# Edge network: the destination lookup as one 192-column product for each chunk, its three parts summed by a tensor_reduce ahead of the add

## Chip and metric

One core of a Trainium2 chip. The metric is the device time of one execution in microseconds. Before the change it is 5301.43 us, the median of 3 runs (5300.5 to 5303.69).

## The reference

Four graph layers, each added to the node features `x` (6250 nodes, 64 wide), over 200000 edges sorted by destination. The change lies in the last one, L3, whose messages come from a small network on every edge:

```python
src, dst = (edge_index[0], edge_index[1])
x = jnp.concatenate([node_features[src], node_features[dst], edge_features], axis=-1)
h = jax.nn.relu(x @ W1.T + b1)
messages = h @ W2.T + b2
agg = jax.ops.segment_sum(messages, dst, num_segments=node_features.shape[0])
```

A gated update (GRU) of the nodes follows. The destinations are drawn as 6250 times the square of a uniform number, so low nodes have many edges and high ones few.

## The kernel before

Nodes lie in 49 tiles of 128, edges in chunks of 128, six chunks to a group (`GC = 6`), 261 groups (`NG`). `W1` is split: the products with node features are made once for each node. The part for sources goes to DRAM (`ptable`, 64 f32 for each node); the part for destinations stays on chip as `qsp`, three bf16 parts of 64 columns whose sum is the f32 value. For each edge the kernel then adds three things: the source's row, gathered from `ptable`; the destination's row, looked up in the tile by a product with a 0/1 matrix; and the edge features times their block of `W1` (`w_e3`, f32).

The work goes by visits: a visit is one group with one tile. A group that straddles a tile's edge is visited once for each tile, so there are 309 visits (`NV`). Four buffers (`DEEP = 4`, index `m`) hold a visit's data. The engines, each in the order of visits:

- GpSimd (POOL), L699: one indirect DMA for each chunk gathers 128 rows of `ptable` into `grow`, a ring of 8 groups. It waits for a free group at L697 (`s_free`).
- SyncE (SP), `group`: waits until the group four back is done (`s_done`), frees a slot (`s_free`), waits for the landing of its own group and tells it (`s_land`).
- ScalarE (ACT), `visit`: the relu (L908), then two transfers for the visit four ahead: the destination numbers broadcast to all partitions (L900, `s_db`) and the edge features (L901, `s_et`).
- TensorE (PE), `visit`: `new` for visit m+2 makes the edge features' product (L962) and the lookups (L966) in one PSUM bank of four (`bank_z`), and signals `s_z`; `seg` (L974) sums visit m's messages by destination into `ps_d`.
- VectorE (DVE), `visit`: the add of PSUM and gathered rows (L1381, signals `s_y` to ACT), the masks by destination for the next visit (L1350), relative destinations (L1354), after the relu the two subtractions that split its result into bf16 parts (L1392, L1400), the sum of an earlier visit's parts (L1364) added to its tile (L1369), and `turned` (L1359), the 0/1 matrix `onehotT` of the visit three ahead, which lets PE go on (`s_ohT`).

The order on each engine is the program's own; there is no planner. `link` and `s_v` are waits of DVE on its own earlier results.

Of the kernel before, what the change touches and what calls it, by code (L numbers as in the profile page):

```python
# [22 lines left out]
P = 128  # L23
N = 6250
E = 200000
H = 64
# [9 lines left out]
GC = 6  # L36
# [5 lines left out]
DEEP = 4  # L42
# [49 lines left out]
def gnn(nc, D, out):  # L92
    with ExitStack() as ctx:
# [3 lines left out]
        def ps(name, shape):  # L97
            return ctx.enter_context(nc.psum_tensor(name, shape, f32))
# [196 lines left out]
        rest0 = late_part3(TB, H)  # L295
        rest1 = late_part3(TB, H)

        ps_acc = ps("ps_acc", [P, 512])
        ps_zz = ps("ps_zz", [P, 2, 512])
        ps_z = [ps_zz[:, 0, :], ps_zz[:, 1, :]]  # L300
        ps_g_odd = ps_zz[:, :, :].rearrange("p b (c f) -> p (b c) f", f=256)
        ps_t = ps("ps_t", [P, 512])
        ps_a = ps("ps_a", [P, 512])
        ps_g = ps("ps_g", [P, TB, 256])
        ps_d = ps_g[:, :, :].rearrange("p (b c) f -> p b (c f)", b=2)
        ps_pq = ps_acc[:, :].rearrange("p (n f) -> p n f", f=2 * H)
        ps_m = ps("ps_m", [P, 512])
        bank_z = [ps_z[0], ps_z[1], ps_t, ps_a]
        bank_w = [ps_z[0], ps_z[1], ps_t, ps_a]
        bank_c = [ps_t, ps_a, ps_m]  # L310

# [607 lines left out]
        def _(pe):  # L919
# [33 lines left out]
            def edge_net():  # L953

                def new(t, m):
                    z = bank_z[m]
                    pe.wait_ge(s_ohT, 1)
                    pe.sem_inc(s_ohT, -1)
                    pe.wait_ge(s_et[m], 16)
                    pe.sem_inc(s_et[m], -16)  # L960
                    for b in range(TH):
                        pe.matmul(z[:, b * 2 * H:(b + 1) * 2 * H], e32t[:, m, b * P:(b + 1) * P], W["w_e3"][:, :],  # L962
                                  start=b == 0, stop=False)
                    for j in range(GC):
                        for p in range(3):
                            last = pe.matmul(z[:, j * H:(j + 1) * H], onehotT[:, m, j * P:(j + 1) * P],  # L966
                                             qsp[:, ds(t, 1), p * H:(p + 1) * H], start=False, stop=j == GC - 1 and p == 2)
                    last.then_inc(s_z, 1)

                def seg(m):  # L970
                    pe.wait_ge(s_rl, 1)
                    pe.sem_inc(s_rl, -1)
                    for j in range(GC):
                        last = pe.matmul(ps_d[:, m % 2, 0:3 * H], masks[:, m, :, j], msg_h[:, m, j, :, :],  # L974
                                         start=j == 0, stop=j == GC - 1)
                    last.then_inc(s_sg, 1)

                def visit(n, m, t):
                    if n is None or n + 2 < NV:
                        new(t, (m + 2) % DEEP)  # L980
                    seg(m)

                new(0, 0)
                t1 = pe.value_load(visit_tab[0:1, 0:1, 3, 3:4].rearrange("o b w -> o (b w)"), min_val=0, max_val=NT - 1)
                new(t1, 1)
                all_visits(pe, 2, 3, visit)

# [288 lines left out]
        def _(v):  # L1276
# [70 lines left out]
            def edge_net():  # L1347
# [8 lines left out]
                def turned(m):  # L1356
                    v.wait_ge(s_db[m], 16)
                    v.sem_inc(s_db[m], -16)
                    v.tensor_scalar(onehotT[:, m, :], dst_rows[:, m, :], pcol[:, 0:1], None, ALU.is_equal).then_inc(s_ohT, 1)  # L1359

                def summed(m):
# [9 lines left out]
                def visit(n, m, g1, c2, t2, before):  # L1371

                    def has(k):
                        return n is None or 0 <= n + k < NV
# [2 lines left out]
                                           skip_runtime_bounds_check_because="the remainder of a group's number")  # L1377
                    v.wait_ge(s_z, 1)
                    v.sem_inc(s_z, -1)  # L1379
                    v.wait_ge(s_land, v.snap(g1 & 511))  # L1380
                    v.tensor_tensor(msg[:, m, :, 2, :], bank_z[m][:, 0:GC * H].rearrange("p (j f) -> p j f", f=H),  # L1381
                                    grow[:, ds(q, 1), :, :].rearrange("p r j f -> p (r j) f"), ALU.add).then_inc(s_y, 1)
                    links = 1
                    if has(1):
                        mask((m + 1) % DEEP, (m + 1) % 2)
                    if has(2):
                        relative(c2, t2, m % 2).then_inc(s_v, 1)
                        links += 1
                    v.wait_ge(s_r1, 1)
                    v.sem_inc(s_r1, -1)  # L1390
                    v.sem_inc(s_done, 1)
                    v.tensor_tensor(msg[:, m, :, 1, :], msg[:, m, :, 0, :], msg_h[:, m, :, 0, :], ALU.subtract).then_inc(s_v, 1)  # L1392
                    if has(-2):
                        summed(m).then_inc(s_v, 1)
                        links += 1
                    if has(-3):
                        links += 1
                    v.wait_ge(s_v, links)
                    v.sem_inc(s_v, -links)
                    v.tensor_tensor(msg[:, m, :, 2, :], msg[:, m, :, 1, :], msg_h[:, m, :, 1, :], ALU.subtract).then_inc(s_rl, 1)  # L1400
                    if has(-2):
                        total(before, m).then_inc(s_v, 1)
                    if has(3):
                        turned((m + 3) % DEEP)

                v.memset(pair[:, :, 0:H], 0.0)
                t1 = v.value_load(visit_tab[0:1, 0:1, 3, 3:4].rearrange("o b w -> o (b w)"), min_val=0, max_val=NT - 1)
# [1 line left out]
                link(v.tensor_copy(drel[:, 0, :], dst_s[:, 0:GC]))  # L1409
                mask(0, 0)  # L1410
                link(relative(c1, t1, 1))
                for m in range(DEEP - 1):
                    turned(m)
                all_visits(v, 0, 4, visit)
                v.wait_ge(s_v, 1)
# [635 lines left out]
```

## Time and profile before

| | |
|---|---|
| median of 3 runs | 5301.43 us |
| span of the profiled execution | 5916.3 us |
| PE busy | 3703.7 us, 63%, 30524 matmuls |
| PE weight loads busy | 2704.7 us, 46%, 30525 |
| DVE busy | 2600.4 us, 44% |
| ACT busy | 1103.0 us, 19% |
| POOL busy | 2097.8 us, 35% |
| q0, the queue of the gathers | 51680 packets, 51.82 MB, 5.1% of the DMA engines |

The span belongs to one execution under the profiler; the median to executions without it, and it is the lower by 614.9 us. A busy share is an average over stages: the edge network is only the last long one. In the costliest groups a line such as L699 stands with its count, its busy time, the mean of one in ns, and the idle time of the engine just ahead of it with what ended most of it; "issue" is time for which the profile shows no wait.

### The profile page before, as it was taken

How to read it: one execution, taken by the hardware profiler on the slowest of the kernel's cores; microseconds unless marked ns; L12 is line 12 of the kernel's file. 1: busy time of each engine (PE TensorE's matmuls, PEld its weight loads, DVE VectorE, ACT ScalarE, POOL GpSimd, SP SyncE). 2: the span in 40 equal slices, each digit the busy share in tenths (PEclk: the TensorE clock that was granted, in tenths of full speed). 3: DMA queues.
4: the chain of work that ended last, by engine and by line, in shares of the span. 5: the costliest groups of instructions: out<-in, count | busy, mean ns of one | idle time of the engine just before them, and what ended most of it. 6: DMA issues, size and time to landing. Idle time of an engine off the chain costs nothing. (4 is left out here: it accounts for less than half of the span.)

```text
span 5916.3 us, 110306 instructions
## 1 busy us (share of the span) xinstructions
PE 3703.7 (63%) x30524; PEld 2704.7 (46%) x30525; DVE 2600.4 (44%) x7102; ACT 1103.0 (19%) x2165; POOL 2097.8 (35%) x2644
## 2 busy tenths in 40 slices
PE   3454276767776979899897344444454555555457
PEld 3443022222223979898896233333333444434346
DVE  5445676666655543312323233333333333333335
ACT  1222023455664012100011000000000000000002
POOL 4554500000000021111112666656656555665550
PEclk5555698888766999999998555555555555555557
DMA  2000000000112514354443122222222222222221
GB/s 118 0 0 0 3 17 28 28 39 39 45 50 97 199 62 153 136 174 159 170 162 97 42 51 54 53 52 56 55 55 55 56 60 57 59 59 56 54 58 29
DMA packets 173664, 404.77 MB, mean 68 GB/s; under 512 B 47902, under 2 KB 109481, under 8 KB 172809
## 3 DMA queue, kind: packets, MB, share of 16 engines
q1 hardware_dynamic: 52409, 259.35, 12.3%
q10 hardware_dynamic: 69360, 91.59, 5.7%
q0 software_dynamic: 51680, 51.82, 5.1%
q14 instruction: 185, 1.52, 0.1%
q8 instruction: 30, 0.49, 0.0%
HBM read 359.52 MB, written 43.07 MB: 68 GB/s over the span
## 5 line engine op out<-in xcount | busy, mean ns | idle before, releaser
L699 POOL DMA_INDIRECT scr<-ptable,src_i x1566 | 1531.2, 978 | 1023.8 <-POOLq L697 564.3
L668 POOL COPY late<-late 128x256 f32<-128x256 f32 (+1 forms) x65 | 26.0, 400 | 2271.4 <-POOLq L666 2271.4
L974 PE MATMUL ps_g<-arena 128*128 128x192 bf16 x1854 | 408.3, 352 | 449.6 <-issue 442.4
L1041 PE MATMUL ps_zz<-scr,arena 128*128 128x192 bf16 x7203 | 611.2, 247 | 65.7 <-PEq L1039 65.7
L1041 PEld LDWEIGHTS ps_zz<-scr,arena 128*128 128x128 fp8e4 x7203 | 600.1, 98 | 75.5 <-issue 73.5
L908 ACT ACTIVATE arena<-arena 128x384 f32<-128x384 f32 x309 | 161.6, 523 | 2433.5 <-ACTq L907 2008.2
L1644 DVE TENSOR_TENSOR stat_w<-arena 128x196 int32 x1350 | 480.2, 356 | 6.1 <-issue 6.1
L974 PEld LDWEIGHTS ps_g<-arena 128*128 128x128 bf16 x1854 | 235.3, 139 | 498.7 <-issue 489.3
L962 PE MATMUL ps_zz<-sb_w_e,arena 64*128 64x128 f32 x930 | 277.6, 430 | 271.7 <-issue 264.4
L1149 PE MATMUL ps_zz<-stat_w,cand 128*128 128x392 fp8e4 x784 | 249.0, 408 | 291.1 <-PEq L1147 287.5
L1041 PE MATMUL ps_zz<-arena 128*128 128x192 bf16 x4802 | 405.8, 247 | 25.3 <-PEq L1039 25.3
L1041 PEld LDWEIGHTS ps_zz<-arena 128*128 128x128 fp8e4 x4802 | 399.7, 98 | 29.4 <-issue 27.9
L962 PEld LDWEIGHTS ps_zz<-sb_w_e,arena 64*128 64x128 f32 x930 | 220.3, 311 | 333.7 <-issue 333.5
L1381 DVE TENSOR_TENSOR arena<-ps_zz,scr 128x384 f32<-128x384 f32 x155 | 86.3, 557 | 602.6 <-DVEq L1379 473.5
L966 PE MATMUL ps_zz<-arena 128*128 (+1 forms) x2790 | 213.5, 238 | 193.5 <-issue 193.2
L1364 DVE TENSOR_REDUCE red<-ps_g 128x64 f32<-128x192 f32 x309 | 109.0, 353 | 486.4 <-DVEq L1363 230.6
L1495 DVE TENSOR_REDUCE arena<-ps_zz 128x64 f32<-128x192 f32 x196 | 70.1, 358 | 563.6 <-DVEq L1493 563.0
L966 PEld LDWEIGHTS ps_zz<-arena 128*128 128x128 bf16 x2790 | 163.4, 127 | 267.3 <-issue 266.4
L1800 DVE TENSOR_TENSOR stat_w<-dst_s,itiles 128x768 bf16<-128x768 int16 x310 | 193.9, 649 | 173.7 <-DVEq L1797 164.5
L823 ACT ACTIVATE arena<-ps_zz 128x392 fp8e4<-128x392 f32 x392 | 192.4, 495 | 333.2 <-ACTq L822 327.3
L962 PE MATMUL ps_t<-sb_w_e,arena 64*128 64x128 f32 x462 | 140.6, 428 | 181.4 <-issue 180.5
L1642 DVE TENSOR_TENSOR scr<-scr,late 128x256 bf16<-128x256 f16 x566 | 165.6, 293 | 161.8 <-issue 116.7
(399 smaller groups left out, 5905.6 us busy)
## 6 DMA issues: line engine op xcount, KB each, us to landing
arena<-a_dram SPq DMA_DIRECT2D x245, 784.0 KB, 4.3
arena<-low_dram ACTq DMA_DIRECT2D x309, 192.0 KB
a_dram<-arena SPq DMA_DIRECT2D x49, 784.0 KB, 3.3
arena<-in_e32g ACTq DMA_DIRECT2D x309, 96.0 KB
scr<-ptable,src_i POOLq DMA_INDIRECT x1566
arena<-in_e16p SPq DMA_DIRECT2D x1, 13387.5 KB, 35.0
x<-in_x_nm SPq DMA_DIRECT2D x1, 1664.0 KB, 8.5
out_nm<-x SPq DMA_DIRECT2D x1, 1664.0 KB
```

Of the source, the lines that this page charges most:

```text
L699: pool.indirect_dma_start(grow[:, g % RING, j, :], None, ptable, bass.IndirectOffsetOnAxis(ap=src_i[:, g * GC + j:g * GC + j + 1], axis=0) ...
L823: act.activation(amat[b][:, :, w * DW:(w + 1) * DW], bank_w[w % GF][:, 0:WC].rearrange("p (s d) -> p s d", d=DW), ACT.Copy, scale=1.0 / SC ...
L908: act.activation(msg[:, m, :, 0, :], msg[:, m, :, 2, :], ACT.Relu).then_inc(s_r1, 1)
L962: pe.matmul(z[:, b * 2 * H:(b + 1) * 2 * H], e32t[:, m, b * P:(b + 1) * P], W["w_e3"][:, :], start=b == 0, stop=False)
L966: last = pe.matmul(z[:, j * H:(j + 1) * H], onehotT[:, m, j * P:(j + 1) * P], qsp[:, ds(t, 1), p * H:(p + 1) * H], start=False, stop=j == ...
L974: last = pe.matmul(ps_d[:, m % 2, 0:3 * H], masks[:, m, :, j], msg_h[:, m, j, :, :], start=j == 0, stop=j == GC - 1)
L1041: last = pe.matmul(ps_z[b % 2][:, 0:3 * H], amat[b][:, i, :], hsp[k % 2][:, i, :], start=(i == 0), stop=(i == NT - 1))
L1149: m = pe.matmul(bank_w[i][:, 0:WC], oh_lo[u][:, :, j], oh_hi[:, u, j, :], start=u < GF and j == 0, stop=False)
L1364: return v.tensor_reduce(red[:, m % 2, :], ps_d[:, m % 2, 0:3 * H].rearrange("p (k f) -> p f k", k=3), AX, ALU.add)
L1642: v.tensor_tensor(oh_lo[u], iota_w[:, k, :, :], key_pairs[:, ds(c + b * CHP, 1), :].broadcast_to([P, P, GW]), ALU.is_equal)
L1644: v.tensor_tensor(oh_hi_i[:, u, :, :, :], src_hot[:, ds(c, GW), :].unsqueeze(3).broadcast_to([P, GW, NT, 2]), dst_word[:, ds(c, GW), :].un ...
L1800: v.tensor_tensor(otile[:, b, :, :], dst_s[:, ds(c + b * SC, SC)].unsqueeze(1).broadcast_to([P, P, SC]), itiles[:, :, :], ALU.is_equal).th ...
```

## The change

Each chunk's lookup becomes one product with all 192 columns of `qsp`, six instead of eighteen in a visit. The three parts then lie side by side in PSUM, so a visit takes three banks instead of one: `ps_front` and `ps_back`, used in turn, take the place of the four `bank_z`. The edge features' product comes after the lookups and is added to the first of the three parts. On DVE a tensor_reduce sums the three parts into `msg`, and the gathered rows are added afterwards, from SBUF. The wait for the rows (`s_land`) stands behind the reduce, the masks and the relative destinations. `turned` moves up to the place behind the add, serves the visit two ahead instead of three, and now waits for the edge features (`s_et`) too, which PE did before. The names `ps_zz`, `ps_t`, `ps_a`, `ps_m`, `ps_acc` become views of the two new tensors.

```diff
@@ -295,17 +295,19 @@
         rest0 = late_part3(TB, H)
         rest1 = late_part3(TB, H)
 
-        ps_acc = ps("ps_acc", [P, 512])
-        ps_zz = ps("ps_zz", [P, 2, 512])
+        ps_front = ps("ps_front", [P, 3, 512])
+        ps_back = ps("ps_back", [P, 3, 512])
+        ps_zz = ps_front[:, 0:2, :]
+        ps_t = ps_front[:, 2, :]
+        ps_a = ps_back[:, 0, :]
+        ps_m = ps_back[:, 1, :]
+        ps_acc = ps_back[:, 2, :]
         ps_z = [ps_zz[:, 0, :], ps_zz[:, 1, :]]
         ps_g_odd = ps_zz[:, :, :].rearrange("p b (c f) -> p (b c) f", f=256)
-        ps_t = ps("ps_t", [P, 512])
-        ps_a = ps("ps_a", [P, 512])
         ps_g = ps("ps_g", [P, TB, 256])
         ps_d = ps_g[:, :, :].rearrange("p (b c) f -> p b (c f)", b=2)
         ps_pq = ps_acc[:, :].rearrange("p (n f) -> p n f", f=2 * H)
-        ps_m = ps("ps_m", [P, 512])
-        bank_z = [ps_z[0], ps_z[1], ps_t, ps_a]
+        edge_z = [z[:, :, 0:2 * 3 * H].rearrange("p b (c k f) -> p b c k f", c=2, k=3) for z in (ps_front, ps_back)]
         bank_w = [ps_z[0], ps_z[1], ps_t, ps_a]
         bank_c = [ps_t, ps_a, ps_m]
 
@@ -953,18 +955,15 @@
             def edge_net():
 
                 def new(t, m):
-                    z = bank_z[m]
+                    z = (ps_front, ps_back)[m % 2]
                     pe.wait_ge(s_ohT, 1)
                     pe.sem_inc(s_ohT, -1)
-                    pe.wait_ge(s_et[m], 16)
-                    pe.sem_inc(s_et[m], -16)
+                    for j in range(GC):
+                        pe.matmul(z[:, j // 2, j % 2 * 3 * H:(j % 2 + 1) * 3 * H], onehotT[:, m, j * P:(j + 1) * P],
+                                  qsp[:, ds(t, 1), :], start=j % 2 == 0, stop=False)
                     for b in range(TH):
-                        pe.matmul(z[:, b * 2 * H:(b + 1) * 2 * H], e32t[:, m, b * P:(b + 1) * P], W["w_e3"][:, :],
-                                  start=b == 0, stop=False)
-                    for j in range(GC):
-                        for p in range(3):
-                            last = pe.matmul(z[:, j * H:(j + 1) * H], onehotT[:, m, j * P:(j + 1) * P],
-                                             qsp[:, ds(t, 1), p * H:(p + 1) * H], start=False, stop=j == GC - 1 and p == 2)
+                        last = pe.matmul(edge_z[m % 2][:, b, :, 0, :], e32t[:, m, b * P:(b + 1) * P],
+                                         W["w_e3"][:, :].rearrange("p (c f) -> p c f", f=H), start=False, stop=True)
                     last.then_inc(s_z, 1)
 
                 def seg(m):
@@ -1356,6 +1355,8 @@
                 def turned(m):
                     v.wait_ge(s_db[m], 16)
                     v.sem_inc(s_db[m], -16)
+                    v.wait_ge(s_et[m], 16)
+                    v.sem_inc(s_et[m], -16)
                     v.tensor_scalar(onehotT[:, m, :], dst_rows[:, m, :], pcol[:, 0:1], None, ALU.is_equal).then_inc(s_ohT, 1)
 
                 def summed(m):
@@ -1377,31 +1378,38 @@
                                            skip_runtime_bounds_check_because="the remainder of a group's number")
                     v.wait_ge(s_z, 1)
                     v.sem_inc(s_z, -1)
-                    v.wait_ge(s_land, v.snap(g1 & 511))
-                    v.tensor_tensor(msg[:, m, :, 2, :], bank_z[m][:, 0:GC * H].rearrange("p (j f) -> p j f", f=H),
-                                    grow[:, ds(q, 1), :, :].rearrange("p r j f -> p (r j) f"), ALU.add).then_inc(s_y, 1)
-                    links = 1
+                    whole = (ps_front, ps_back)[m % 2][:, :, 0:2 * 3 * H].rearrange("p b (c k f) -> p b c f k", c=2, k=3)
+                    sums = msg[:, m, :, 2, :].rearrange("p (b c) f -> p b c f", c=2)
+
+                    def linked(links):
+                        v.wait_ge(s_v, links)
+                        v.sem_inc(s_v, -links)
+
+                    links = 2 if has(-3) else 1
+                    v.tensor_reduce(sums, whole, AX, ALU.add).then_inc(s_v, 1)
                     if has(1):
                         mask((m + 1) % DEEP, (m + 1) % 2)
                     if has(2):
                         relative(c2, t2, m % 2).then_inc(s_v, 1)
                         links += 1
+                    linked(links)
+                    v.wait_ge(s_land, v.snap(g1 & 511))
+                    v.tensor_tensor(sums, sums, grow[:, ds(q, 1), :, :].rearrange("p r (b c) f -> p (r b) c f", c=2),
+                                    ALU.add).then_inc(s_y, 1)
+                    if has(2):
+                        turned((m + 2) % DEEP)
                     v.wait_ge(s_r1, 1)
                     v.sem_inc(s_r1, -1)
                     v.sem_inc(s_done, 1)
                     v.tensor_tensor(msg[:, m, :, 1, :], msg[:, m, :, 0, :], msg_h[:, m, :, 0, :], ALU.subtract).then_inc(s_v, 1)
+                    links = 1
                     if has(-2):
                         summed(m).then_inc(s_v, 1)
                         links += 1
-                    if has(-3):
-                        links += 1
-                    v.wait_ge(s_v, links)
-                    v.sem_inc(s_v, -links)
+                    linked(links)
                     v.tensor_tensor(msg[:, m, :, 2, :], msg[:, m, :, 1, :], msg_h[:, m, :, 1, :], ALU.subtract).then_inc(s_rl, 1)
                     if has(-2):
                         total(before, m).then_inc(s_v, 1)
-                    if has(3):
-                        turned((m + 3) % DEEP)
 
                 v.memset(pair[:, :, 0:H], 0.0)
                 t1 = v.value_load(visit_tab[0:1, 0:1, 3, 3:4].rearrange("o b w -> o (b w)"), min_val=0, max_val=NT - 1)
@@ -1409,7 +1417,7 @@
                 link(v.tensor_copy(drel[:, 0, :], dst_s[:, 0:GC]))
                 mask(0, 0)
                 link(relative(c1, t1, 1))
-                for m in range(DEEP - 1):
+                for m in range(2):
                     turned(m)
                 all_visits(v, 0, 4, visit)
                 v.wait_ge(s_v, 1)
```

## Rows read from the trace of the kernel before

**Rows 1.** The page: span, and the span in 40 slices of 148 us
```profile
span 5916.3 us, 110306 instructions
...
POOL 4554500000000021111112666656656555665550
```

**Rows 2.** Sums by window, the edge network: busy us (instructions) of each engine, clock, DMA
```profile
3250.00:5830.00 2580.00, 1282.83 (x9202) 971.92 (x9203) 932.83 (x2463) 163.16 (x311) 1517.02 (x1552) 0.50 0.24 55
```

**Rows 3.** The page, costliest groups: busy us, mean ns, idle before
```profile
L699 POOL DMA_INDIRECT scr<-ptable,src_i x1566 | 1531.2, 978 | 1023.8 <-POOLq L697 564.3
```

**Rows 4.** Waits, whole span: us in total, times, longest
```profile
POOL scr L699 <- POOLq L697: 564.3, 97, 11.6
...
POOL scr L699 <- issue: 459.4, 1469, 6.1
```

**Rows 5.** Timeline, PE and POOL: start us, us, engine, instruction, idle before
```profile
4502.15 0.95 POOL L699 DMA_INDIRECT scr<-ptable,src_i  x1 [0.30 <-issue]
4503.07 0.37 PE L962 MATMUL ps_t<-sb_w_e,arena 64*128 64x128 f32 x1 [2.47 <-issue]
...
4504.48 0.37 PE L962 MATMUL ps_t<-sb_w_e,arena 64*128 64x128 f32 x1 [1.05 <-issue]
...
4514.53 1.15 PE L974 MATMUL ps_g<-arena 128*128 128x192 bf16 x6
...
4515.61 1.65 PE L962 MATMUL ps_a<-sb_w_e,arena 64*128 64x128 f32 x6
...
4516.32 0.95 POOL L699 DMA_INDIRECT scr<-ptable,src_i  x1 [5.49 <-POOLq L697]
...
4517.19 1.14 PE L966 MATMUL ps_a<-arena 128*128 x18
...
4518.14 1.15 PE L974 MATMUL ps_g<-arena 128*128 128x192 bf16 x6
```

**Rows 6.** Timeline, last gather and last sum
```profile
5780.90 0.95 POOL L699 DMA_INDIRECT scr<-ptable,src_i  x1 [0.30 <-issue]
...
5822.34 0.23 DVE L1369 TENSOR_TENSOR arena<-arena,red 128x64 f32 x1 [0.25 <-DVEq L1281]
```

**Rows 7.** Timeline, DVE, one visit and the start of the next
```profile
4514.15 0.56 DVE L1381 TENSOR_TENSOR arena<-ps_zz,scr 128x384 f32<-128x384 f32 x1 [8.72 <-DVEq L1379]
...
4514.63 0.55 DVE L1350 TENSOR_TENSOR arena<-drel,itiles 128x768 bf16<-128x768 int16 x1
...
4515.09 0.23 DVE L1354 TENSOR_SCALAR drel<-dst_s,tbase 128x6 int16 x1
...
4515.60 0.56 DVE L1392 TENSOR_TENSOR arena<-arena 128x384 f32<-128x384 f32 x1 [0.28 <-DVEq L1390]
...
4516.07 0.35 DVE L1364 TENSOR_REDUCE red<-ps_g 128x64 f32<-128x192 f32 x1
...
4516.57 0.56 DVE L1400 TENSOR_TENSOR arena<-arena 128x384 f32<-128x384 f32 x1
...
4517.18 0.41 DVE L1359 TENSOR_SCALAR arena<-arena,pcol 128x768 bf16<-128x768 bf16 x1
...
4517.51 0.55 DVE L1381 TENSOR_TENSOR arena<-ps_t,scr 128x384 f32<-128x384 f32 x1
```

**Rows 8.** DVE groups by shape: busy us, mean ns, idle before
```profile
L1364 DVE TENSOR_REDUCE red<-ps_g 128x64 f32<-128x192 f32 x309 | 109.0, 353 | 486.4 <-DVEq L1363 230.6 <-remote 128.8 <-issue 70.9
...
L1664 DVE TENSOR_REDUCE mm<-arena 128x13 f32<-128x1664 int32 x1 | 1.9, 1876 | 0.0
```

**Rows 9.** Timeline, gathers with DVE instructions beside them
```profile
4518.84 0.95 POOL L699 DMA_INDIRECT scr<-ptable,src_i  x1 [0.30 <-issue]
4518.95 0.56 DVE L1392 TENSOR_TENSOR arena<-arena 128x384 f32<-128x384 f32 x1 [0.27 <-issue]
...
4520.10 1.20 POOL L699 DMA_INDIRECT scr<-ptable,src_i  x1 [0.30 <-issue]
...
4520.53 0.41 DVE L1359 TENSOR_SCALAR arena<-arena,pcol 128x768 bf16<-128x768 bf16 x1
```

## Prediction

> **What bounds the kernel now.** I read the slices first: the change touches only the edge network, which is the last long stretch, from slice 22 on, where POOL is busy in every slice until the last [rows 1]. The sums by window give that stretch: in 2580 us PE is busy 50%, VectorE (DVE) 36%, POOL 59%, with the TensorE clock granted at 0.50, its lower level of 1.2 GHz [rows 2]. Nobody is full, so the question is who waits for whom.
>
> POOL issues 1566 gathers of 978 ns each [rows 3], with 0.30 us of issue behind each: 1531.2 + 459.4 = 1990.6 us of work that can't be shortened by anything else in the kernel. The rest of its time, 564.3 us in 97 pieces, it waits at L697 for a free group of rows [rows 4], that is, for DVE's visits. DVE in turn waits for PE. And PE waits for nothing that the profile shows: at 4503 us its products start 1.4 us apart with "issue" in front of them, while POOL issues gathers; at 4514, behind a stretch in which POOL stood still for 5.49 us, the same products run back to back [rows 5]. So the profiled execution is held back by PE instructions that are slow while POOL gathers.
>
> The reader must now set the profile against the time. The profiled span is 5916.3 us, the median of the runs 5301.4: 615 us less. If the timed runs lack PE's stalls, POOL doesn't wait (564 us less) and the pile of visits at the end goes as well: the last gather ends at 5781.85, the last sum at 5822.57, 41 us in which DVE works off about nine visits where one or two would be left, some 30 us [rows 6]. 5916.3 - 564.3 - 30 = 5322, within 0.4% of 5301. So I take the timed stage to be POOL's issue of gathers and nothing else, 7.63 us for each of the 261 groups (1990.6 / 261), 6.44 us for each of the 309 visits. A check from the other side: outside the stage the profile has 5916.3 - 2555 (busy + issue + waits) - 41 = 3320 us, which leaves 5301 - 3320 = 1981 us for it, against POOL's 1991.
>
> In the Trainium skill, Runtime: NRT & Kernel Launch, the section on the preamble and postamble gives 6.2 us as a gap between a profile's total and the reported time that is the same for every kernel. By that rule these runs would take about 5910 us and PE's stalls would be the kernel's own. The measured median is 615 us lower, so the trace disagrees.
>
> **The change on PE.** Unstalled, a visit is 6 half products of edge features 1.65 us, 18 lookups 1.14 us, 6 sums by destination 1.15 us; with gaps 3.61 us from one to the next [rows 5]. The 18 lookups of 64 columns become 6 of 192: 1152 columns either way, and six products of 192 columns are what the sums by destination are: 1.15 us. Saving 0 us in PE's own time; 30 products with their loads become 18, 60 instructions 36. The order of the two kinds in a bank costs nothing. PE stays at 3.6 us in a visit of 6.44.
>
> **The change on DVE.** Added: a reduce of 1152 elements from PSUM. By the reduces of 192 (353 ns) and of 1664 elements (1876 ns) [rows 8] an element costs (1876 - 353) / 1472 = 1.035 ns, so it takes 353 + 960 x 1.035 = 1347 ns; below by the elements alone 1.19 us, above by the larger row's whole price 1.88 us. I take 1.35, the line through the rows. The add then reads SBUF twice; L1392 does, in 0.56 us, as long as the old add.
>
> The visit as it stands runs 3.36 us start to start: add 0.48, mask 0.46, relative 0.51 with the wait for ScalarE's relu, then 0.47, 0.50, 0.61 to `turned`, and 0.33 for that [rows 7]. After the change: reduce 1.27 (1.35 less the 0.08 by which starts overlap), mask 0.46, relative with its link 0.3; then the add, and 1.45 from its start to L1392 as now (4515.60 - 4514.15), in which `turned` (0.41) takes the place of mask and relative; then 0.47, 0.50 and 0.68 for the last subtraction and the sum. Sum 5.13 us, 1.77 more, 547 us over 309 visits. All of it lies under POOL: 5.13 against 6.44. The reduce, mask and relative now stand ahead of the wait for the rows, so for the first visit of a group they run in DVE's idle time and what follows the landing is as long as before. Were the cover gone, the price would be those 547 us.
>
> Where is the cover thinnest? Each of the 49 tiles adds a visit for the group that it shares, and tiles shrink towards the end, since destinations are 6250 times a square: the last full tile has 200000 x (sqrt(6144/6250) - sqrt(6016/6250)) = 2068 edges, 2.7 groups, so 1.37 visits a group and 5.13 x 1.37 = 7.0 us against 7.63. Still under; two visits in one group lag 2.6 us and the next single one makes that good, and the ring lets POOL run about four groups ahead. The last group's rows find its reduce already done: end +0 to 3 us.
>
> **Waits that move.** Two sets of banks instead of four: PE's product for visit m+2 goes into the banks that DVE reads in visit m, so it waits until `turned` behind that read. From there PE needs 2.8 us and then does the sums by destination of m, 1.15; DVE wants the first in 5.13 + 2.2 = 7.3 us at the earliest. Covered. Queued behind `turned`'s new wait (the edge features' transfer) are DVE's two subtractions and sums, and behind them PE and s_done; but ScalarE issues that transfer two visits ahead, 10 us or more, where the old order gave one visit for the destination rows and no wait shows there. 0 us.
>
> **The one touch on POOL.** `turned` (L1359) can lengthen a gather: the gather at 4520.10 took 1.20 us with L1359 beside it from 4520.53, its neighbour 0.95 [rows 9]. The mean of 978 against 955 ns says this costs 23 ns x 1566 = 36 us now. The change moves `turned` from 3.03 us behind the add's start to 0.48 behind it. The gathers are 1.26 us apart, so against POOL's beat that is 3.03 - 2 x 1.26 = 0.51 before and 0.48 after: nearly the same place, hence 0 us. Bounds: no gather touched -36, all 309 touched 309 x 0.25 - 36 = +41.
>
> The Trainium skill's SBUF — State Buffer, section "SBUF: two separate sides", speaks against the change: it gives the port pair that DVE shares with GpSimd as a whole-instruction lock also to a DVE instruction with two SBUF inputs, against GpSimd work that reads SBUF, and the add becomes one. The row: L1392, two SBUF inputs, lies from 4518.95 on wholly in the gather at 4518.84, which took 0.95 [rows 9]. The trace doesn't bear the rule out for gathers.
>
> **Sum.** 0 (PE) + 0 (DVE, covered) + 0 (`turned`) + 0 to 3, of which I take 1 (end): 5301.4 + 1, 5302 us.
>
> **The rivals.** (A) The timed runs do have PE stalls, hidden in my sum because other parts of the kernel are also quicker without a profile. If those 3320 us are 5% quicker, 166 us, POOL waits that long, and 24 of 60 PE instructions less give back 40%, 66 us: 5235. At the profile's full size it would be 564 x 0.4 = 226 us, 5075, but then the median would lie near the span. For it: the stalls are no fault of any wait; against: the two sums above. Chance 0.15. (B) `turned` meets the gathers otherwise than before. To the faster side -36, 5265, chance 0.08; to the slower side +41, 5342, chance 0.12. (C) DVE becomes the limit in the last tiles. That needs over 7.63 / 1.37 = 5.57 us a visit; at the upper bound of the reduce a visit takes 5.66, 7.75 a group, 0.12 us over for some 40 groups, +5 us, and +14 if the gathers are 3% quicker without a profile: about 5315. Chance 0.07. (D) The add holds the gathers as `turned` does: 309 x 0.25 = 77 us, 5379. Against it the row above; chance 0.03.
>
> **The numbers.** Forecast 0.55. 0.2% is 10.6 us, about what a measurement of this kernel can tell from none. Faster 0.15 + 0.08 = 0.23, same 0.55, slower 0.12 + 0.07 + 0.03 = 0.22. The likeliest case's own range is 5292 to 5312. The range to hold 8 in 10 takes in both sides of B and C and A's smaller half: 5255 to 5345.
>
> **What the profile after would show.** POOL: 1566 gathers at 0.97 to 0.99 us, issue about 460 us. PE: 36 matmul and load instructions a visit. If stalls go by the instruction, POOL's wait at L697 falls from 564 towards 340 us and the profiled span to about 5690 us, while the timed median stays: the clearest sign of my reading. DVE: a reduce at 1.35 us, mostly in front of an idle wait. I am wrong if the median moves with the span (A), if the gathers' mean leaves 978 ns by more than 10 (B, D), or if DVE shows no idle time ahead of the add in the last tiles (C).

## The result, and the profile after

The changed kernel takes 5352.6 us (median of 4 runs, 5350.5 to 5357.4) against 5302.6 us before in the same job: ratio 1.0095, 95% interval [1.0083, 1.0107]. It is 50 us slower.

The page of the changed kernel: span, POOL in 40 slices of 134 us, the gathers in the costliest groups.

```profile
span 5348.7 us, 102892 instructions
...
POOL 4555510000000001111111127777777777777771
...
L701 POOL DMA_INDIRECT scr<-ptable,src_i x1566 | 1564.3, 999 | 481.7 <-issue 398.2
```

The waits, over the whole span, and the sums of the edge network's window (columns as in [rows 2]):

```profile
POOL scr L701 <- issue: 398.2, 1307, 0.3
...
DVE arena L1397 <- SPq L570: 346.1, 168, 5.4
...
POOL scr L701 <- POOLq L699: 83.4, 259, 4.8
```

```profile
3200.00:5240.00 2040.00, 1169.94 (x5530) 874.65 (x5530) 1341.20 (x2760) 160.51 (x307) 1562.38 (x1564) 0.50 0.30 69
```

The span is 5348.7 us, 568 less than before [rows 1], and now agrees with the timed median. POOL's wait of 564 us [rows 4] is gone: of the 83.4 us at L699, 259 x 0.305 = 79 are the 0.3 us that stand behind every gather, so the 1566 gathers run from the first to the last without a stop. That is the bound I had inferred, now seen. But the gathers take 1564.3 us where a floor of 0.955 us each, the time of a gather with nothing in its way [rows 5], would give 1495.5: 69 us over. The order of work on DVE in that stage, with the gathers beside it:

```profile
4300.33 0.56 DVE L1397 TENSOR_TENSOR arena<-arena,scr 128x384 f32<-128x384 f32 x1 [0.81 <-SPq L570]
4300.51 1.21 POOL L701 DMA_INDIRECT scr<-ptable,src_i  x1 [0.30 <-issue]
4300.81 0.41 DVE L1360 TENSOR_SCALAR arena<-arena,pcol 128x768 bf16<-128x768 bf16 x1
...
4301.78 0.56 DVE L1404 TENSOR_TENSOR arena<-arena 128x384 f32<-128x384 f32 x1 [0.56 <-DVEq L1402]
4302.02 1.14 POOL L701 DMA_INDIRECT scr<-ptable,src_i  x1 [0.31 <-issue]
...
4303.36 1.35 DVE L1389 TENSOR_REDUCE arena<-ps_back 128x384 f32<-128x1152 f32 x1
4303.47 0.96 POOL L701 DMA_INDIRECT scr<-ptable,src_i  x1 [0.30 <-issue]
...
4304.63 0.55 DVE L1349 TENSOR_TENSOR arena<-drel,itiles 128x768 bf16<-128x768 int16 x1
4304.73 1.27 POOL L701 DMA_INDIRECT scr<-ptable,src_i  x1 [0.30 <-issue]
```

Three of the four gathers that start here are long, and in front of each long one a DVE instruction is already running: the add (4300.33, ends 4300.89), the first subtraction (4301.78, ends 4302.34), the mask (4304.63, ends 4305.18). The gather of 4303.47, with the reduce running, is not: 0.96. The pieces of DVE by shape in the stage, and the stage's last gather and last sum:

```profile
L1389 DVE TENSOR_REDUCE arena<-ps_front 128x384 f32<-128x1152 f32 x154 | 208.3, 1353 | 101.3 <-DVEq L1380 100.4 <-PE ps_back L965 0.9
...
L1360 DVE TENSOR_SCALAR arena<-arena,pcol 128x768 bf16<-128x768 bf16 x307 | 142.3, 463 | 0.0
```

```profile
5237.73 0.95 POOL L701 DMA_INDIRECT scr<-ptable,src_i  x1 [0.30 <-issue]
...
5254.96 0.23 DVE L1370 TENSOR_TENSOR arena<-arena,red 128x64 f32 x1 [0.25 <-DVEq L1280]
```

The reduce costs 1.35 us as predicted. `turned` (L1360) takes 463 ns in the mean where 0.41 us stood in [rows 7]: DVE too is held beside gathers. The end lag is 5255.2 - 5238.7 = 16.5 us instead of 41 [rows 6].

### The profile page after: what moved, and what is told of

It is laid out like the page before. It is cut to its first block and busy times, and to the rows that moved or that the text cites. A ratio compares the mean times of both kernels' runs of the same rounds, so it can differ in the third digit from the quotient of the medians.

```text
span 5348.7 us, 102892 instructions
## 1 busy us (share of the span) xinstructions
PE 3580.5 (67%) x26816; PEld 2605.2 (49%) x26817; DVE 3011.9 (56%) x7411; ACT 1101.7 (21%) x2165; POOL 2127.0 (40%) x2644
## 5 line engine op out<-in xcount | busy, mean ns | idle before, releaser
L701 POOL DMA_INDIRECT scr<-ptable,src_i x1566 | 1564.3, 999 | 481.7 <-issue 398.2
L1040 PE MATMUL ps_front<-scr,arena 128*128 128x192 bf16 x7203 | 611.4, 247 | 65.7 <-PEq L1038 65.7
L1040 PEld LDWEIGHTS ps_front<-scr,arena 128*128 128x128 fp8e4 x7203 | 600.3, 98 | 75.3 <-issue 73.5
L962 PE MATMUL ps_front<-arena 128*128 (+1 forms) x930 | 176.6, 363 | 467.0 <-PEq L960 467.0
L962 PE MATMUL ps_back<-arena 128*128 x924 | 175.5, 363 | 410.1 <-PEq L960 410.1
L1148 PE MATMUL ps_front<-stat_w,cand 128*128 128x392 fp8e4 x784 | 244.7, 402 | 291.2 <-PEq L1146 289.9
L1040 PE MATMUL ps_front<-arena 128*128 128x192 bf16 x4802 | 405.9, 247 | 25.2 <-PEq L1038 25.2
L1040 PEld LDWEIGHTS ps_front<-arena 128*128 128x128 fp8e4 x4802 | 399.7, 98 | 29.3 <-issue 27.8
L825 ACT ACTIVATE arena<-ps_front 128x392 fp8e4<-128x392 f32 x588 | 288.5, 495 | 440.7 <-ACTq L824 431.9
L1148 PE MATMUL ps_front<-stat_w,scr 128*128 128x392 fp8e4 x874 | 245.1, 368 | 94.3 <-PEq L1146 91.0
L1389 DVE TENSOR_REDUCE arena<-ps_front 128x384 f32<-128x1152 f32 x155 | 209.7, 1353 | 102.1 <-DVEq L1380 101.1
```

The lines of the kernel that those rows point to most:

```text
L701: pool.indirect_dma_start(grow[:, g % RING, j, :], None, ptable, bass.IndirectOffsetOnAxis(ap=src_i[:, g * GC + j:g * GC + j + 1], axis=0) ...
L825: act.activation(amat[b][:, :, w * DW:(w + 1) * DW], bank_w[w % GF][:, 0:WC].rearrange("p (s d) -> p s d", d=DW), ACT.Copy, scale=1.0 / SC ...
L962: pe.matmul(z[:, j // 2, j % 2 * 3 * H:(j % 2 + 1) * 3 * H], onehotT[:, m, j * P:(j + 1) * P], qsp[:, ds(t, 1), :], start=j % 2 == 0, stop ...
L1040: last = pe.matmul(ps_z[b % 2][:, 0:3 * H], amat[b][:, i, :], hsp[k % 2][:, i, :], start=(i == 0), stop=(i == NT - 1))
L1148: m = pe.matmul(bank_w[i][:, 0:WC], oh_lo[u][:, :, j], oh_hi[:, u, j, :], start=u < GF and j == 0, stop=False)
L1389: v.tensor_reduce(sums, whole, AX, ALU.add).then_inc(s_v, 1)
```

## The experiments

The theory that the two profiles suggest: POOL sets the time, and the 50 us are gathers that DVE's instructions lengthen, at first thought the tensor_scalar ones (theory of the gathers, or of the beat). The rivals: DVE's longer visit costs them (DVE's work); any instruction with two SBUF inputs holds a gather, so the add does (rival D); and, for the bound itself, PE's instructions cost time outside the profiler too (rival A). The "theory of two SBUF inputs" of the expectations is rival D, "the floor" is 0.955 us for each gather. Ratios are to the kernel before on the same chip. The gather is L699 in kernels made from before, L701 or L702 in the others.

**1. One lookup part instead of three, in the kernel before.** It leaves out two thirds of the destination lookup; DVE, ACT and POOL keep the old order.

```diff
-                        for p in range(3):
+                        for p in range(1):
```

> The kernel before with one of the three lookup parts left out (6 lookups of 64 columns instead of 18; part of the computation is left out). PE then has as few instructions as after the change, while DVE, ACT and POOL keep the order of before. If the timed stage is POOL's issue of gathers alone, the time stays at 5302 us within 8, while the profiled span falls by more than 500 us to about 5300 and POOL's waits nearly vanish; the profile then shows how the gathers are met by DVE in the timed kernel before, and their mean should be 0.965 to 0.975 us (15 to 30 us over a floor of 0.955 each). If PE's instructions cost time outside the profiler too, the time falls by 20 us or more.

5303.4 us, ratio 1.0002 [0.9993, 1.0012]. Page and waits:

```profile
span 5305.1 us, 102274 instructions
...
L699 POOL DMA_INDIRECT scr<-ptable,src_i x1566 | 1518.8, 970 | 481.7 <-issue 398.6
```

```profile
DVE arena L1381 <- SPq L568: 928.8, 261, 9.7
...
POOL scr L699 <- issue: 398.6, 1307, 0.3
...
POOL scr L699 <- POOLq L697: 83.2, 259, 4.6
```

12 PE products less in a visit are worth nothing in time, and DVE, not POOL, is the one that waits (929 us for landed rows). Since DVE, ACT and POOL have the order of before and the time is the same, I take this trace for that of the timed kernel before, without the stalls: gathers 1518.8 us, 23 over the floor. The changed kernel's 1564.3 is 45.5 more, of the 50 that it is slower.

**2. `turned` back at the end of the visit, in the changed kernel.** 

```diff
-                    if has(2):
-                        turned((m + 2) % DEEP)
                     v.wait_ge(s_r1, 1)
...
                         total(before, m).then_inc(s_v, 1)
+                    if has(2):
+                        turned((m + 2) % DEEP)
```

> The changed kernel with `turned` back at the end of the visit. If the 50 us come from gathers that DVE's tensor_scalar instructions lengthen, the time moves only as the gathers' mean does: 1566 times the change of the mean from 999 ns, somewhere between 5290 and 5365 us. If the 50 us come from DVE's longer visit, the later matrix makes PE and DVE wait and the time rises above 5360.

5369.0 us, 1.0125 [1.0108, 1.0142]: above 5360, as the theory of DVE's work had it. But the gathers stay at 1565.5 us, so the 16 us more than in the changed kernel are elsewhere: the adds of the last visits start 5.72 us apart (5.38 in the changed kernel) and the last sum ends at 5278.4, 35.5 us behind the last gather (5242.9), 19 more than in the changed kernel (columns as in [rows 7]).

```profile
5254.47 0.56 DVE L1397 TENSOR_TENSOR arena<-arena,scr 128x384 f32<-128x384 f32 x1 [0.39 <-DVEq L1386]
...
5260.19 0.56 DVE L1397 TENSOR_TENSOR arena<-arena,scr 128x384 f32<-128x384 f32 x1 [0.40 <-DVEq L1386]
...
5278.21 0.23 DVE L1370 TENSOR_TENSOR arena<-arena,red 128x64 f32 x1 [0.25 <-DVEq L1280]
```

So a longer visit does cost time here, by the end lag: rival C, in a variant only.

**3. and 4. Two instructions in other forms, in the changed kernel.** `pcol_t` holds the partition's number in bf16 along a row, `tb16` the tiles' first nodes in int16.

```diff
-                    v.tensor_scalar(onehotT[:, m, :], dst_rows[:, m, :], pcol[:, 0:1], None, ALU.is_equal)
+                    v.tensor_tensor(onehotT..., dst_rows..., pcol_t..., ALU.is_equal)
```

> The changed kernel with `turned` as a tensor_tensor against a row of bf16 numbers of the partition instead of a tensor_scalar. Theory of the gathers: no gather beside it is lengthened any more, 25 to 40 us less, 5312 to 5328 us. Theory of two SBUF inputs (the add, now this too, holds the gathers): more gathers lengthened, 5360 or more. Theory of DVE's work: the instruction takes 0.55 instead of 0.41 us or more, so no gain, 5353 or a little above.

5330.3 us, 1.0051 [1.0035, 1.0068]; gathers 1546.0 us. That is 22 us less than the changed kernel, 2 us above the range that the theory of the gathers gave, but not for its reason: in this trace `turned`, now with two SBUF inputs, is running at the start of 139 gathers and lengthens them by 37 us (118 and 19 us in the changed kernel), while the mask's share falls from 38 to 14 us. The form changed where everything behind it lies.

```diff
-                    return v.tensor_scalar(drel[:, n2, :], dst_s[:, ds(c, GC)], tbase[:, ds(t, 1)], None, ALU.subtract)
+                    return v.tensor_tensor(drel[:, n2, :], dst_s[:, ds(c, GC)], tb16[...].broadcast_to([P, GC]), ALU.subtract)
```

> The changed kernel with the relative destinations as a tensor_tensor of int16 instead of a tensor_scalar. Theory of the gathers: the roughly 160 gathers that it and the mask lie beside lose what they have over 0.955 us, if it is this instruction and not the mask: 30 to 45 us less, 5308 to 5322. If it is the mask, no change. Theories of DVE's work and of two SBUF inputs: no change or slower, 5353 or above.

5340.2 us, 1.0074 [1.0057, 1.0091]; gathers 1559.4 us. In this trace the mask still lengthens 160 gathers, by 37 us, exactly as in the changed kernel: it is the mask and not its neighbour, and my picture of only tensor_scalar holding gathers was wrong. The time fell by 12 us, 5 by the gathers. Of the rest the two profiles show 6.2 us ahead of the first gather (it starts at 3191.3 us against 3197.5) and 1.8 us behind the last sum, both outside the stage; why, no run shows.

**5. DVE's new order without the reduce, in the kernel before.**

```diff
+                        mask((m + 1) % DEEP, (m + 1) % 2)
+                        relative(c2, t2, m % 2).then_inc(s_v, 1)
...
                     v.wait_ge(s_land, v.snap(g1 & 511))
...
-                        mask((m + 1) % DEEP, (m + 1) % 2)
-                        relative(c2, t2, m % 2).then_inc(s_v, 1)
+                        turned((m + 3) % DEEP)
...
                         total(before, m).then_inc(s_v, 1)
-                        turned((m + 3) % DEEP)
```

> The kernel before (18 lookups, no reduce) with DVE's order of the change: mask and relative destinations ahead of the wait for the rows, `turned` (still three ahead) right behind the add. It tells the order from the reduce. Theory of the beat: what lengthens a gather is where these instructions fall against POOL's 1.26 us beat, so the order alone can move the time, either way, inside 5279 (no gather lengthened) to 5380; its profile is slowed by PE as that of before is, so only the time counts. If the reduce alone is the cause (it shifts mask and relative by its 1.35 us in every backlogged visit), the time stays within 10 us of 5302; I expect this, since without a reduce the mask runs right behind the previous visit.

5302.5 us, 1.0000 [0.9991, 1.0009]; gathers 1516.0 us. The order alone costs nothing. Its profile was not slowed by PE, with all 18 lookups in it; I had expected that it would be.

**6. The old order with the reduce, in the changed kernel.** 

```diff
                     v.tensor_reduce(sums, whole, AX, ALU.add).then_inc(s_v, 1)
-                        mask((m + 1) % DEEP, (m + 1) % 2)
-                        relative(c2, t2, m % 2).then_inc(s_v, 1)
...
                     v.wait_ge(s_land, v.snap(g1 & 511))
...
                                     ALU.add).then_inc(s_y, 1)
-                        turned((m + 2) % DEEP)
+                        mask((m + 1) % DEEP, (m + 1) % 2)
+                        relative(c2, t2, m % 2).then_inc(s_v, 1)
...
                         total(before, m).then_inc(s_v, 1)
+                        turned((m + 2) % DEEP)
```

> The changed kernel with DVE's old order around the wait: reduce, wait for the rows, add, mask, relative, and `turned` at the end. The first visit of each group then meets the gathers as the kernel before does. Theory of the beat: gathers lengthened by 25 to 40 us in all instead of 69; the end of the stage grows as with `turned` at the end (19 us there); together 5320 to 5345. If DVE's work as such costs the 50 us: 5353 or more, with the gathers' mean still at 999 ns.

5286.1 us, 0.9968 [0.9956, 0.9980]; gathers 1500.0 us, 4.5 over the floor, where I had put 25 to 40. All of the change's PE and DVE work is in it, and it is faster than both kernels. Its timeline:

```profile
4300.88 0.95 POOL L701 DMA_INDIRECT scr<-ptable,src_i  x1 [0.30 <-issue]
4301.03 0.56 DVE L1391 TENSOR_TENSOR arena<-arena,scr 128x384 f32<-128x384 f32 x1 [2.78 <-SPq L570]
4301.51 0.55 DVE L1349 TENSOR_TENSOR arena<-drel,itiles 128x768 bf16<-128x768 int16 x1
...
4302.13 0.95 POOL L701 DMA_INDIRECT scr<-ptable,src_i  x1 [0.30 <-issue]
...
4303.38 0.95 POOL L701 DMA_INDIRECT scr<-ptable,src_i  x1 [0.30 <-issue]
4303.45 0.56 DVE L1407 TENSOR_TENSOR arena<-arena 128x384 f32<-128x384 f32 x1
...
4304.06 0.45 DVE L1360 TENSOR_SCALAR arena<-arena,pcol 128x768 bf16<-128x768 bf16 x1
4304.44 1.34 DVE L1388 TENSOR_REDUCE arena<-ps_back 128x384 f32<-128x1152 f32 x1
4304.64 0.95 POOL L701 DMA_INDIRECT scr<-ptable,src_i  x1 [0.30 <-issue]
```

The add and the mask start inside a gather (0.15 and 0.63 us behind 4300.88) and end before the next begins (the mask at 4302.06); the second subtraction starts 0.07 us behind 4303.38; `turned` fits between. What runs as 4304.64 begins is the reduce. All four gathers are at the floor.

**7. and 8. The mask and `turned` in forms that take 0.95 us each**, in the changed kernel and, by the same edit, in the kernel before. `drel` becomes f32, `turned` compares with `pcol` in f32.

```diff
-        drel = sb("drel", [P, 2, GC], i16)
+        drel = sb("drel", [P, 2, GC])
...
-                    v.tensor_scalar(onehotT[:, m, :], dst_rows[:, m, :], pcol[:, 0:1], None, ALU.is_equal)
+                    v.tensor_tensor(onehotT[:, m, :], dst_rows[:, m, :], pcol[:, 0:1].broadcast_to([P, GC * P]), ALU.is_equal)
```

> The changed kernel with the mask and `turned` in forms that mix f32 and 16-bit operands, so that DVE runs them at one element a cycle, 0.95 us each instead of 0.55 and 0.41. DVE's visit grows by 0.9 us to 6.0. Theory of the beat (only the fast 16-bit forms and the tensor_scalar forms hold a gather): the gathers' mean falls to 955 to 962 ns, that is 55 to 69 us less in the stage, while the visits of the last tiles now exceed POOL's pace and add 10 to 40 us at the end: 5295 to 5335. If any DVE instruction with two SBUF inputs holds a gather, longer ones hold more: above 5370.

5474.7 us, 1.0329 [1.0313, 1.0344]; gathers 1687.9 us.

> The kernel before with the same two plain forms; DVE's visit is 4.3 us, well under POOL's 7.6 for a group. Theory of the beat: the 23 us of lengthened gathers vanish, 5279 to 5285 us, faster than both kernels. If two SBUF inputs are what holds a gather: slower, 5320 or more. If the lengthening of gathers is not what sets the time: 5302.

5442.4 us, 1.0265 [1.0251, 1.0279]; gathers 1657.1 us. I expected a gain and got 162 us over the floor instead of 23:

```profile
4309.88 0.95 DVE L1359 TENSOR_TENSOR arena<-arena,pcol 128x768 bf16<-128x768 bf16 x1
...
4309.98 1.67 POOL L699 DMA_INDIRECT scr<-ptable,src_i  x1 [0.30 <-issue]
...
4314.64 0.56 DVE L1381 TENSOR_TENSOR arena<-ps_zz,scr 128x384 f32<-128x384 f32 x1 [3.82 <-SPq L568]
4315.12 0.95 DVE L1350 TENSOR_TENSOR arena<-drel,itiles 128x768 bf16<-128x768 f32 x1
...
4315.72 1.17 POOL L699 DMA_INDIRECT scr<-ptable,src_i  x1 [0.30 <-issue]
```

The gather of 4309.98 takes 1.67 us, with `turned` running from 0.10 us before it to 4310.83. A fast form is not needed; an instruction that reads SBUF twice holds a gather too, the longer the more. My theory of the fast forms fell here. But length is only part of it: 80 of the 162 us are gathers that the second subtraction holds (274 of them, 48 in experiment 1), an instruction that the edit doesn't touch; it only lies elsewhere.

**9. A useless PSUM copy ahead of the mask, in the changed kernel.**

```diff
                     v.tensor_reduce(sums, whole, AX, ALU.add).then_inc(s_v, 1)
+                    v.tensor_copy(cand_flat[:, 0:P], (ps_front, ps_back)[m % 2][:, 0, 0:P])
```

> The changed kernel with one more instruction on DVE: a copy of 128 columns from the PSUM bank just summed into a spare tile, between the reduce and the mask. It does nothing useful and adds about 0.2 us to each visit, 60 us of DVE work in all. In the changed kernel 160 gathers start while the mask runs and wait for its end, 37 us in all; a mask that starts 0.1 us or more later starts inside the gather instead. Theory of the beat: the kernel with more work is faster, 5315 to 5335 us, and hardly any gather is lengthened by the mask. Theory of DVE's work: slower, 5355 to 5415.

5350.5 us, 1.0086 [1.0070, 1.0101]; gathers 1565.6 us; the mask still holds 169 of them. Neither theory's number. The copy took 0.28 us, 86 us over 309 visits, and cost nothing, which speaks against DVE's work as the cause, but shifting one instruction didn't take it out of the gathers' way: a delay moves everything behind it too, and DVE meets other gathers.

**10. Only mask and relative moved back, behind the add and `turned`.** 

```diff
-                        mask((m + 1) % DEEP, (m + 1) % 2)
-                        relative(c2, t2, m % 2).then_inc(s_v, 1)
...
                         turned((m + 2) % DEEP)
+                        mask((m + 1) % DEEP, (m + 1) % 2)
+                        relative(c2, t2, m % 2).then_inc(s_v, 1)
```

> The changed kernel with only the mask and the relative destinations moved back behind the wait for the rows, after the add and `turned`. Theory of the beat: the 37 us of gathers that the mask lengthens go or shrink, those of `turned` stay (25 us), so the gathers' mean falls to 965 to 980 ns and the time to 5305 to 5330 us. If the order is worth nothing: 5353.

5426.8 us, 1.0230 [1.0215, 1.0246]; gathers 1639.8 us: 97 us above my range, and 74 us slower than the changed kernel where I had expected it faster. It puts the mask and the second subtraction across the start of a gather in most visits:

```profile
4301.23 0.55 DVE L1349 TENSOR_TENSOR arena<-drel,itiles 128x768 bf16<-128x768 int16 x1
...
4301.29 1.32 POOL L701 DMA_INDIRECT scr<-ptable,src_i  x1 [0.30 <-issue]
...
4302.84 0.56 DVE L1409 TENSOR_TENSOR arena<-arena 128x384 f32<-128x384 f32 x1
4302.91 1.31 POOL L701 DMA_INDIRECT scr<-ptable,src_i  x1 [0.30 <-issue]
```

**11. Experiment 6 once more.**

> The changed kernel in DVE's old order once more, with more rounds, since it beat both kernels: 5286 us within 5, ratio to the kernel before 0.995 to 0.999, its gathers' mean 956 to 960 ns, against a floor of 955.

5288.1 us, 0.9965 [0.9951, 0.9978].

```profile
span 5286.3 us, 102892 instructions
...
L701 POOL DMA_INDIRECT scr<-ptable,src_i x1566 | 1502.9, 960 | 481.7 <-issue 398.4
```

The twelve traces without PE's stalls in one table, the median time against the time that the gathers took in the one profiled execution:

| kernel | median us | gathers us | difference |
|---|---|---|---|
| before, one lookup part | 5303.4 | 1518.8 | 3784.6 |
| before, new order | 5302.5 | 1516.0 | 3786.5 |
| before, plain forms | 5442.4 | 1657.1 | 3785.3 |
| changed | 5352.6 | 1564.3 | 3788.3 |
| changed, `turned` last | 5369.0 | 1565.5 | 3803.5 |
| changed, `turned` as tensor_tensor | 5330.3 | 1546.0 | 3784.3 |
| changed, relative as tensor_tensor | 5340.2 | 1559.4 | 3780.8 |
| changed, plain forms | 5474.7 | 1687.9 | 3786.8 |
| changed, shifted mask | 5350.5 | 1565.6 | 3784.9 |
| changed, mask behind the add | 5426.8 | 1639.8 | 3787.0 |
| changed, old order | 5286.1 | 1500.0 | 3786.1 |
| changed, old order again | 5288.1 | 1502.9 | 3785.2 |

Over a range of 189 us the time is the gathers' time plus a constant, within 5 us of 3785; the one exception is the kernel with the end lag.

## Why the prediction was wrong

The range was 5255 to 5345, the forecast no change. Step by step:

**The bound: right.** The timed stage is POOL's issue of gathers. The change took 12 products from a visit, the profiled span went down to the timed median and the time didn't follow; experiment 1 shows the same by itself. Rival A is dead. What was wrong in the bound's sum is that the 1990.6 us "can't be shortened": the gathers' own time is from 1500 to 1688 us in these kernels, by what DVE does beside them.

**PE: right** (0 us). Where I was wrong is why the profile of before shows PE stalled: "if stalls go by the instruction" gave a span of about 5690, and it came to 5348.7. Experiments 5 and 8 have 18 lookups in every visit and spans of 5296.2 and 5440.6 without a stall. What stalls PE in that one profile is open.

**DVE: right in size.** The reduce took 1.35 us; the back-to-back visit 5.38 instead of 5.13 us, still covered. Experiments 6 and 9 show that its work costs nothing. The end lag is 16.5 against 15.2 us in experiment 1, +1.3, as put. (The last full tile has 2076 edges by the formula given, not 2068; still 2.7 groups.)

**The one touch on POOL: wrong, and this is the step that failed.** It put at 0 us what the change does to the gathers; the runs showed +45.5. It had two faults. First, it gave `turned` alone the power to hold a gather, on the row of the gather at 4520.10 that took 1.20 us [rows 9]. The same view has, just ahead of it, the second subtraction, with two SBUF inputs:

```profile
4519.92 0.56 DVE L1400 TENSOR_TENSOR arena<-arena 128x384 f32<-128x384 f32 x1
```

It was running as that gather started; `turned` began 0.43 us inside. So the prediction didn't ask where the mask and the subtractions would fall when the reduce is put in front. Second, it dismissed rival D on one row: L1392 from 4518.95 beside the gather of 4518.84 [rows 9]. That instruction began 0.11 us behind the gather's start. What counts is which of the two starts first.

Counted over the gathers of the changed kernel's trace (lengthened: over 0.99 us): of 162 that start with the mask running and at least 0.15 us of it to go, 160 are lengthened; of 303 with the reduce running, none; of 35 with the add from SBUF running, 24, and the other 11 adds had started at most 0.04 us ahead, a tie. Where none of these instructions runs at the start and the mask (149 times), the add (161), `turned` (135) or a subtraction (145 and 250) begins inside the gather, none is lengthened. In the kernel of experiment 1 the add has an input in PSUM: of 68 gathers that start under it none is long. The extra is the instruction's end less the gather's start less 0.125 us: for the mask above 4305.18 - 4304.73 - 0.125 = 0.325, which makes 1.28, and the gather took 1.27. For the gather of 4520.10 the second subtraction gives 4520.48 - 4520.10 - 0.125 = 0.255, which makes 1.21; it took 1.20. The median error of that formula over the mask's 160 is 0.005 us. Given each lengthened gather to the one instruction that is running at its start and ends last, and measured against the commonest gather of its trace (0.952 or 0.955 us), the extra is this, in us; in none of the thirteen traces are more than 0.3 us left without such an instruction.

| trace | mask | `turned` | add | first subtraction | second subtraction |
|---|---|---|---|---|---|
| before (stalled profile) | 3.6 | 1.3 | 0 | 4.0 | 27.8 |
| experiment 1 | 4.8 | 6.0 | 0 | 8.7 | 9.6 |
| changed | 37.9 | 18.6 | 7.8 | 4.5 | 5.5 |
| experiment 6 | 7.3 | 0.2 | 0.2 | 0.2 | 2.4 |
| experiment 8 | 53.5 | 24.0 | 0 | 9.2 | 80.5 |
| experiment 10 | 57.1 | 7.2 | 0 | 1.1 | 84.6 |

The Trainium skill's page SBUF — State Buffer, section "SBUF: two separate sides", has this rule: of a DVE instruction in a 2-port mode, or with two SBUF inputs against a GpSimd one that reads SBUF, and the GpSimd instruction, whichever starts first gets the shared port pair for the whole instruction, and the other blocks. The runs bear out that the order of the starts decides (160 of 162 against none of 149 for the mask). They don't show the gather keep the pair to its end: the mask that starts inside a gather takes its usual 0.55 us. The prediction said that the trace did not bear the rule out, on a row in which the gather had started first, and gave rival D 0.03.

From experiment 1 to the changed kernel the mask adds 33 us, `turned` 13, the add 8, and the two subtractions give back 8: together the 45.5 within 1. So rival B's slower side was right in the direction only: its instruction, `turned`, made 13 of the 50 us and not 41; rival D's mechanism is the one that acts, but its instruction, the add, made 8 and not 77; most is the mask, which neither priced. The prediction's 36 us "now" were not `turned`'s either (1.3 of them were), and in the timed kernel they are 23.

**What in the change does it** is neither the wide product nor the reduce (experiment 6 has both and is 0.3% faster than before) nor the new order (experiment 5 has it and loses nothing), but the two together. My explanation is this: the add is released by the landing of rows, and so by POOL's beat of 1.26 us; what DVE does behind it has a nearly fixed place against the gathers, and the reduce in front of the mask puts that one across a gather's start. The traces fit. An instruction of the mask's length that fell at random would be running at a gather's start about 130 times in 309 (an estimate, 309 x 0.546 / 1.304, the mean distance of the starts); the mask is so 37 times in experiment 1, 210 in the changed kernel, 259 in experiment 10. In experiment 6 it is so 157 times, but only 71 of them have enough of it left to hold the gather. That the add's release is what fixes the place is argued; no run takes it away.

## What to carry over

- When GpSimd issues gathers without a pause and sets the time, every VectorE instruction with two SBUF inputs, or a tensor_scalar of this size (768 bf16), is a possible delay of a gather, however idle VectorE is; what counts is whether it runs as the gather starts. The reduce from PSUM (0 of 303) and the add with one input in PSUM (0 of 68) are free of it.
- A waiter woken by the producer's own beat can be in phase with it. Here the same work costs 4 to 144 us of longer gathers depending on its order alone (experiments 6 and 10), and a small shift is no cure (experiment 9): look, for each order, at what runs as the gathers start, and time several.
- A row against a rule needs the rule's condition in it. Mine lacked it: who starts first. And a row for a cause needs every line of its moment: mine left out the instruction that was running.

## Not expected of the hardware

A gather issued by GpSimd (0.955 us, 0.30 to the next) is held by the VectorE instruction that is running as it starts (two SBUF inputs, f32 or 16-bit, 0.56 or 0.95 us long alike, or the tensor_scalar of 768 bf16 elements): it grows by what is left of that instruction, less 0.125 us. One that starts inside the gather doesn't hold it. An instruction with two SBUF inputs that starts less than about 0.045 us ahead of the gather loses the tie: the gather takes its 0.95 us and the instruction 0.59 to 0.63 instead of 0.56 (28 times in the changed kernel). The tensor_scalar is held the other way round as well: in all 141 cases of the changed kernel in which `turned` started 0.49 to 0.70 us behind a gather's start it ended 1.13 us behind it, 0.43 to 0.62 us long instead of 0.41, and the gather was not lengthened; as a tensor_tensor (experiment 3) it took 0.55 us there. Why the profile of before, and no other here, shows PE stalled while POOL gathers (1.4 us between products [rows 5]) stays open.
